# Image 3 of the first stage: one product and four low halves from GpSimd to VectorE

## The chip, the cores and the metric

The kernel runs on all 8 cores of one Trainium2 chip. Each core takes 4 of the 32 images and works alone. The time is the device time in microseconds (us) of the slowest core. Engines are named as the profile names them: PE is TensorE's matmul, PEld its weight load, DVE is VectorE, ACT is ScalarE, POOL is GpSimd, SP is SyncE, which here only issues DMAs. Each engine works through its own instruction queue in order; engines wait for each other through counting semaphores.

## The reference

The input is 32 images of 32 x 32 tokens with 64 channels. Six layers follow one another:

```python
x = window_attention(ln(x)) + x ; x = x + gelu(ln(x) @ fc1) @ fc2      # 4 heads, 8x8 windows shifted by 4
out = (x @ (W_left + W_eq)) * rowsum(x @ W_right) * sigmoid(x @ W_gate)
x = layer_norm(out @ W_out + x) * scale + bias
t = t + softmax(z z^T) z                    # z = ln(t), attention of 1024 tokens, no weights
t = t + expert_choice_ffn(ln(t))            # 32 experts, 8 tokens each
t = t + attention_qkv(ln(t))                # Wq, Wk, Wv
t = t + routed_ffn(ln(t))                   # 8 experts, 2 per token
```

The change touches the first two lines of layers only: in the code they are the stage "blocks". The third attention ("attend") starts before the blocks of the last images are done.

## The kernel before, in words

A core holds its four images, numbered 0 to 3, in `t` as 128 partitions x 8 tiles x 64 channels. Most TensorE work is done in f16 with every value split in two: the **high half** is the value rounded to f16 (ScalarE, `cut_high`, L114), the **low half** is the value less its high half (`cut_low`, L120, a subtraction of two operands in SBUF, written in f16). Both halves lie beside each other in `hl`; TensorE turns them (`turn`, L135), and VectorE or ScalarE copies the turned halves out of PSUM into `xT` (`take_turned`, L143). A layer norm is a chain: sum and centring on VectorE (L79, L85), squaring on ScalarE (L92), the sum of squares on VectorE (L98), the power -0.5 on GpSimd (L104), the product with it (`norm_apply`, L107), then the two halves.

For every image n, stage blocks has these chains, cut into numbered steps:

- `windows n 0`, `windows n 1`: the weighed values of the windows are divided by their sums (L537, L539) into `on`, and `on` is cut in halves (`co`). `merge n 0`, `merge n 1` turn it back, project it, and add it to `t` (L550).
- `wide n 0` to `wide n 9`: the second layer norm (`ln2`), four quarters of gelu (L662) and their low halves (L565), the second matmul, and the sum into `t` (L569). Then `t` itself is cut in halves (`cx`) and GpSimd adds the row of the output bias to `t` (L699).
- `gate n 0` to `gate n 8`: the second layer, from the turned `cx`; it makes `u` (L582, L587), which is cut in halves (`cu`), turned, copied and multiplied by W_out, and L593 makes the sum.
- `last n 0` to `last n 3`: its layer norm, whose apply (L111), scale (L738) and bias (L741) are GpSimd's; it ends in `t`, ready for the attention.

In the stage attend, `far n k` and `near n k` are the parts of the layer norm of image n's attention, `score n m` and `weigh n m` TensorE's matmuls for eight tiles m, `exp`, `high` and `low` what ScalarE and VectorE do between the two. `score n 0` needs image n's `xT` and a copy of it with the halves exchanged, which SP fetches by DMA (L1012). The first `weigh 0 0` uses PSUM banks that `gate 3 8` has used, and waits for it.

The order of each engine's queue is written out by hand in `ORDER`, one text per engine: an engine performs exactly these steps in exactly this order. `pool: weights c` are low halves of the experts' weights (GpSimd's at L1465, 128x1024), work that nothing near it waits for.

Of the kernel before, what the change touches and what calls it, by code (L numbers as in the profile page):

```python
# [16 lines left out]
B = IMAGES // CORES  # L17
# [102 lines left out]
def cut_low(nc, ln, n1, w, x, engine=None, n=C, high=0):  # L120

    engine = engine or nc.vector
    engine.wait_ge(ln["high"], n1)
    low = C - high
    engine.tensor_tensor(w["hl"][:, :, low:low + n], x[:, :, 0:n], w["hl"][:, :, high:high + n],  # L125
                         ALU.subtract).then_inc(ln["pair"], 1)
# [274 lines left out]
def stage_blocks(net):  # L401

    nc, sem = net.nc, net.sem
    sb = Room(nc, net.rooms["window"])
    wn, ww, wa, wg = net.wk
# [9 lines left out]
    on = sb("bl_on", [P, NT, C], F32)  # L415
# [3 lines left out]
    th, u1, u, scaled_y = (sb("bl_" + s, [P, NT, C], F32) for s in ("th", "u1", "u", "scaled_y"))  # L419
# [4 lines left out]
    ln1, ln2, ln3 = net.norms  # L424
    co, cx, cu = net.cuts
# [16 lines left out]
    t = net.t  # L442
# [2 lines left out]
    USED = slice(0, MASKED.stop)  # L445

    LAG, GAP = 3, 2

    def first(n):

        return n == 0
# [53 lines left out]
    def vector(dve):  # L505
# [23 lines left out]
        def score(n, c):  # L529
            dve.wait_ge(scored, piece_count(n, 4, c))  # L530
            nc.vector.tensor_reduce(top[:, c % 2], tiles(bank(wb + c % 2)), AX.X, ALU.max,
                                    negate=True).then_inc(maxed, 1)

        def windows(n, step):
            sums = bank(wb + 3)[:, 0:16 * (HD + 1)].rearrange("p (h e) -> p h e", e=HD + 1)
            dve.wait_ge(weighed, piece_count(n, 4, 2 * step + 1))
            nc.vector.reciprocal(rinv[:, step].unsqueeze(2), sums[:, :, HD:HD + 1]).then_inc(inverted, 1)  # L537
            dve.wait_ge(inverted, piece_count(n, 2, step))
            nc.vector.tensor_tensor(  # L539
                on[:, 4 * step:4 * step + 4].rearrange("p t (a d) -> p (t a) d", a=HEADS),  # L540
                sums[:, :, 0:HD], spread(rinv[:, step], HD),
                ALU.mult).then_inc(co["normed"] if step else divided, 1)
# [10 lines left out]
        def wide(n, step):  # L553
            if step == 0:
                dve.wait_ge(stored["x1"], n + 1)
                if not first(n):
                    dve.wait_ge(ln2["normed"], n)
                norm_sum(nc, ln2, n + 1, t[:, n], ww)
                norm_centre(nc, ln2, n + 1, t[:, n], ww)
            if step == 1:  # L560
                norm_sumsq(nc, ln2, n + 1, ww)
            if 4 <= step < 8:
                a, tok = quarter(step - 4)
                dve.wait_ge(gelued, piece_count(n, 4, step - 4))
                nc.vector.tensor_tensor(gll[:, a, tok], gel[:, a, tok], glh[:, a, tok],  # L565
                                        ALU.subtract).then_inc(gl_cut, 1)
            if step == 9:
                dve.wait_ge(ffn_out, n + 1)
                nc.vector.scalar_tensor_tensor(t[:, n], tiles(bank(fb + 1)), IWS, t[:, n],  # L569
                                               ALU.mult, ALU.add).then_inc(cx["normed"], 1)  # L570

        def gate(n, step):
            if step == 0:
                take_turned(nc, cx, n + 1, wg, bank16(gb))
            if step == 1:
                dve.wait_ge(rh_taken, n + 1)
                nc.vector.scalar_tensor_tensor(rl[:], tiles(bank(gb + 1)), IWS, rh[:],
                                               ALU.mult, ALU.subtract).then_inc(rl_taken, 1)
            if step == 4:
                dve.wait_ge(left_ready, n + 1)  # L580
                dve.wait_ge(tanhed, n + 1)
                nc.vector.scalar_tensor_tensor(u1[:], th[:], 1.0, tiles(bank(gb)), ALU.add,  # L582
                                               ALU.mult).then_inc(lefted, 1)
            if step == 5:
                dve.wait_ge(lefted, n + 1)
                dve.wait_ge(rowsummed, n + 1)
                nc.vector.tensor_tensor(u[:], tiles(bank(gb + 1)), u1[:], ALU.mult).then_inc(cu["normed"], 1)  # L587
            if step == 7:
                take_turned(nc, cu, n + 1, wg, bank16(gb + 1))
            if step == 8:  # L590
                dve.wait_ge(biased["out"], n + 1)
                dve.wait_ge(outed, n + 1)
                nc.vector.scalar_tensor_tensor(t[:, n], tiles(bank(gb)), IWS, t[:, n],  # L593
                                               ALU.mult, ALU.add).then_inc(stored["y"], 1)
# [93 lines left out]
    def gpsimd(pool):  # L688
# [29 lines left out]
        def wide(n, step):  # L718
            if step == 1:
                norm_rstd(nc, ln2, n + 1, ww, net.nhalf[:])  # L720
            if step == 2:
                norm_apply(nc, ln2, n + 1, ww, nc.gpsimd)
                cut_low(nc, ln2, n + 1, ww, ww["xn"], nc.gpsimd)
            if step == 9:
                cut_low(nc, cx, n + 1, wg, t[:, n], nc.gpsimd)
                add_row(t[:, n], t[:, n], "out")

        def gate(n, step):
# [195 lines left out]
def piece_count(n, per, k):  # L924

    return per * n + k + 1
# [963 lines left out]
def stage_route(net, d):  # L1890
# [268 lines left out]
    def tensor(pe):  # L2159
# [163 lines left out]
        blocks: gate 0 7, wide 1 4, windows 2 1, wide 1 5, gate 0 8, last 0 0, wide 1 6, wide 1 7, last 0 1, merge 2 0  # L2323
        blocks: score 3 1, wide 1 9, merge 2 1, wide 2 0, gate 1 0, wide 2 1, gate 1 1, score 3 2, score 3 3
        attend: far 0 0
        blocks: gate 1 4, gate 1 5, windows 3 0, windows 3 1, gate 1 7, gate 1 8, last 1 0
        attend: far 0 2
        blocks: merge 3 0, merge 3 1, last 1 1, wide 2 4, wide 2 5, wide 2 6, wide 2 7, wide 3 0, wide 3 1, wide 2 9
        blocks: gate 2 0, gate 2 1
        attend: near 0 4, far 1 0  # L2330
        blocks: wide 3 4, wide 3 5
        attend: far 1 2
        blocks: gate 2 4, gate 2 5, wide 3 6, wide 3 7, gate 2 7, wide 3 9, gate 2 8, last 2 0, gate 3 0, last 2 1
        blocks: gate 3 1, gate 3 4, gate 3 5
        attend: near 1 4, far 2 0
        blocks: gate 3 7, gate 3 8
        attend: low 0 1, far 2 2
# [202 lines left out]
        blocks: wide 0 1, wide 0 2, windows 1 1, wide 0 9, wide 1 1, wide 1 2, gate 0 6, windows 2 1, last 0 1  # L2540
        blocks: last 0 2, wide 1 9, last 0 3, wide 2 1, wide 2 2, gate 1 6
        pool: weights 8
        blocks: windows 3 1
        attend: far 0 3, far 0 6, near 0 2
        blocks: last 1 1, wide 3 1, wide 2 9, wide 3 2, last 1 2, last 1 3
        attend: far 1 3
        blocks: gate 2 6
        attend: far 1 6
        pool: weights 9
        blocks: wide 3 9  # L2550
        attend: near 1 2
        blocks: last 2 1, last 2 2, last 2 3, gate 3 6
        pool: weights 10
        attend: far 2 3, far 2 6
        blocks: last 3 1
# [255 lines left out]
```

## Time and profile before

| what | value |
|---|---|
| three runs, median | 391.6 us (390.79 to 392.4) |
| the profiled execution's own time | 390.59 us |
| its span on the slowest core, core 5 | 388.8 us |
| spans of the 8 cores | 384.9 to 388.8 us |
| busy over the span: PE / DVE / ACT / POOL | 300.1 / 299.0 / 280.4 / 240.8 us |
| POOL's L125 (low halves), all 30 | 128x512 or 128x504, near 1.15 us each |

The span is the time from the first instruction to the last on one core. The profiled execution's own time is 1.8 us above it. All eight cores show the same order of starts and the same waits in the stretch that is changed, moved by up to 4 us against each other. All times below are core 5's, counted from the start of its span. The last step of image 3 in stage blocks ends near 160 us.

### The profile page before, as it was taken

To read this page: it belongs to the slowest core of one execution; us is meant where nothing else is said; L and a number is where in the kernel's file an instruction comes from. 1 tells how busy PE (TensorE), PEld (TensorE's weight loads), DVE (VectorE), ACT (ScalarE), POOL (GpSimd) and SP (SyncE) were. 2 spreads that over 40 slices of the span, in tenths; PEclk is the share of its full clock that TensorE was granted. 3 is DMA by queue.
4 is the path that set the end of the run, shared out by engine and by line. 5 is a ranking of instruction groups with operands and counts; after the bars stand their busy time and mean duration, and the time that the engine had idled before them with its cause. 6 is when DMAs were issued, how large, how long until landed. Compare 5 with 4: busy or idle time off the path is not lost.

```text
span 388.8 us, 10354 instructions; the slowest of 8 cores (384.9 to 388.8 us)
## 1 busy us (share of the span) xinstructions
PE 300.1 (77%) x4296; PEld 217.5 (56%) x4296; DVE 299.0 (77%) x567; ACT 280.4 (72%) x463; POOL 240.8 (62%) x193
## 2 busy tenths in 40 slices
PE   2359888687774568898999984669999999986661
PEld 1136555354543434685876872248987888982310
DVE  6667994879768266868369897899898898779896
ACT  2345876979585387968598943538898888968983
POOL 7652362161966959657386314225479999997974
PEclk9986996999997699999899995989999999999997
DMA  5655323101100120102010100001000000000001
GB/s 141 141 116 110 106 60 74 45 19 56 58 2 2 24 59 2 29 2 81 2 29 2 30 17 0 23 7 42 3 3 15 3 16 3 2 4 0 30 27 54
DMA packets 7977, 13.97 MB, mean 36 GB/s; under 512 B 1940, under 2 KB 3289, under 8 KB 7930
## 3 DMA queue, kind: packets, MB, share of 16 engines
q1 hardware_dynamic: 5900, 8.54, 9.3%
q10 hardware_dynamic: 2030, 4.76, 4.5%
q8 instruction: 34, 0.56, 0.6%
q14 instruction: 13, 0.11, 0.1%
HBM read 6.74 MB, written 1.05 MB: 20 GB/s over the span
## 4 chain that ended last, share of the span: by engine, by line
PE 44%; DVE 21%; ACT 12%; POOL 10%; issue 7%; DMA 4%; ACTq 1%; SPq 0%; DVEq 0%
PE banks L1155 3%; PE banks L1859 3%; PE banks L1861 3%; POOL work_rstd L104 3%; PE banks L139 2%; PE banks L1832 2%; ACT f_mixed_s L2116 2%; POOL work_hl L125 2%; PE banks L835 2%; DMA su_bias_f<-in_rpb_dram 2%; PE banks L816 2%; DVE work_xT L150 2%; PE banks L1874 1%; POOL a_prl L1761 1%; PE banks L1878 1%
## 5 line engine op out<-in xcount | busy, mean ns | idle before, releaser
L1761 POOL TENSOR_TENSOR a_prl<-a_pr,a_prh 128x896 f16<-128x896 f32 x32 | 60.6, 1912 | 25.8 <-ACT a_prh L1742 25.5
L104 POOL TENSOR_TENSOR work_rstd<-work_ss,nhalf 128x8 f32<-128x8 f32 x28 | 49.2, 1757 | 41.5 <-DVE work_ss L98 41.5
L1688 DVE TENSOR_REDUCE a_nmax<-banks 128x1 f16<-128x1024 f32 x32 | 39.1, 1221 | 2.2 <-PE banks L1832 1.2
L1085 ACT ACTIVATE a_ex<-banks,shift 128x1024 f32<-128x1024 f32 x32 | 34.7, 1108 | 6.2 <-PE banks L1142 5.9
L1737 ACT ACTIVATE a_pr<-banks 128x1024 f32<-128x1024 f32 x32 | 32.3, 1022 | 7.0 <-PE banks L1861 6.2
L125 POOL TENSOR_TENSOR work_hl<-work_xn,work_hl 128x504 f16<-128x504 f32 (+1 forms) x18 | 21.2, 1176 | 22.9 <-ACT work_hl L117 22.9
L1859 PE MATMUL banks<-a_qx,a_kh 128*128 128x128 f16 x256 | 32.2, 222 | 0.4 <-DVE a_qm L1692 0.4
L1861 PE MATMUL banks<-a_qm,a_kl 128*128 128x128 f16 x256 | 32.2, 222 | 0.0
L92 ACT ACTIVATE work_sq<-held 128x512 f32<-128x512 f32 x28 | 17.6, 629 | 18.6 <-DVE held L85 9.7
L1050 DVE TENSOR_TENSOR a_exl<-a_ex,a_exh 128x1024 f16<-128x1024 f32 x20 | 26.5, 1347 | 5.0 <-ACT a_exh L1092 5.0
L1742 ACT ACTIVATE a_prh<-a_pr 128x896 f16<-128x896 f32 x32 | 29.8, 950 | 0.4
L139 PE MATMUL banks<-half_consts,work_hl 128*128 128x128 f16 x224 | 19.5, 239 | 11.8 <-POOL work_hl L125 7.6
L1141 PE MATMUL banks<-work_xT 128*128 128x512 f16 x64 | 24.5, 383 | 4.2 <-DMA a_xTb<-work_xT 1.7
L1859 PEld LDWEIGHTS banks<-a_qx,a_kh 128*128 128x128 f16 x256 | 25.3, 99 | 3.9 <-DVE a_qm L1692 2.8
L1861 PEld LDWEIGHTS banks<-a_qm,a_kl 128*128 128x128 f16 x256 | 25.5, 99 | 0.9 <-issue 0.2
L139 PEld LDWEIGHTS banks<-half_consts,work_hl 128*128 128x128 f16 x224 | 15.5, 108 | 16.9 <-issue 9.5
L1142 PE MATMUL banks<-work_xT,a_xTb 128*128 128x512 f16 x64 | 24.5, 383 | 0.0
L150 DVE COPY work_xT<-banks 128x1024 f16<-128x1024 f16 x24 | 16.4, 685 | 10.4 <-PE banks L139 10.3
L1879 PE MATMUL banks<-a_vl,a_prh 128*128 128x66 f16 x224 | 23.9, 192 | 0.0
L1878 PE MATMUL banks<-a_vh,a_prh 128*128 128x66 f16 x224 | 23.9, 194 | 0.0
L1155 PEld LDWEIGHTS banks<-xn,a_ex 128*128 128x128 f32 x192 | 23.0, 192 | 1.5 <-ACT a_ex L1085 0.5
L111 POOL TENSOR_TENSOR work_xn<-held,work_rstd 128x512 f32<-128x512 f32 x22 | 22.9, 1042 | 1.4
(281 smaller groups left out, 1127.9 us busy)
## 6 DMA issues: line engine op xcount, KB each, us to landing
staged<-in_experts_dram ACTq DMA_DIRECT2D x8, 256.0 KB, 3.8
staged<-in_experts_dram ACTq DMA_DIRECT2D x4, 512.0 KB, 3.6
tokens<-in_x_dram SPq DMA_DIRECT2D x4, 256.0 KB, 7.1
bl_qg<-qk_high SPq DMA_DIRECT2D x8, 128.0 KB, 3.2
bl_km<-qk_high SPq DMA_DIRECT2D x16, 64.0 KB, 2.9
a_xTb<-work_xT SPq DMA_DIRECT2D x8, 128.0 KB, 2.4
out_dram<-tokens SPq DMA_DIRECT2D x4, 256.0 KB, 2.1
bl_qg<-qk_low SPq DMA_DIRECT2D x4, 128.0 KB, 3.3
```

The lines of the kernel that those rows point to most:

```text
L104: nc.gpsimd.tensor_tensor(w["rstd"], w["ss"], nhalf, ALU.pow).then_inc(ln["rstd"], 1)
L125: engine.tensor_tensor(w["hl"][:, :, low:low + n], x[:, :, 0:n], w["hl"][:, :, high:high + n], ALU.subtract).then_inc(ln["pair"], 1)
L139: last = nc.tensor.transpose(bank[:, g * P:(g + 1) * P], w["hl"][:, g, 0:2 * C], ident16)
L1085: nc.scalar.activation(exps(at), ps_s[:, m % 2], ACT.Exp, bias=shift[:]).then_inc(exped, 1)
L1155: return nc.tensor.matmul(outs[ha][:, g], e[:, P * g:P * g + P], xn1[ha][:, m], start=m == 0 and g in FRESH[ha], stop=False, skip_group_ch ...
L1688: nc.vector.tensor_reduce(nmax[:, g, C:C + 1], ps_a, AX.X, ALU.max, negate=True).then_inc(maxed, 1)
L1737: nc.scalar.activation(pr[:, g % RING], ps_s[:, g % 2], ACT.Exp).then_inc(exped, 1)
L1742: nc.scalar.activation(prh[:, g % RING], pr[:, g % RING, 0:P * SPLIT], ACT.Copy).then_inc(high, 1)
L1761: nc.gpsimd.tensor_tensor(prl[:, r], pr[:, r, 0:P * SPLIT], prh[:, r], ALU.subtract).then_inc(low, 1)
L1859: nc.tensor.matmul(out, kh[h][:, keys], qx[h][:, queries], start=True, stop=False, skip_group_check=True)
L1861: last = nc.tensor.matmul(out, kl[h][:, keys], qm[h][:, queries], start=False, stop=True, skip_group_check=True)
L1878: nc.tensor.matmul(out, high_j, vh[h][:, j], start=False, stop=False, skip_group_check=True)
```

## The change

For image 3 alone, five operations go from GpSimd's queue to VectorE's: the low half of `on` (new step `windows 3 2`), the product of the second layer norm (`wide 3 2`), the low halves of that norm (`wide 3 3`), of `t` (`wide 3 10`) and of `u` (`gate 3 6`). Each new step of VectorE waits until the earlier images' count of the same semaphore is complete. GpSimd keeps `wide 3 9`, in which it now waits for VectorE's low half before it adds the row. The places in VectorE's queue:

```diff
+        def low_of_windows(n):
+            dve.wait_ge(co["pair"], n)
+            cut_low(nc, co, n + 1, wa, on[:])
...
+            if step == 2:
+                dve.wait_ge(ln2["normed"], n)
+                norm_apply(nc, ln2, n + 1, ww)
+            if step == 3:
+                dve.wait_ge(ln2["pair"], n)
+                cut_low(nc, ln2, n + 1, ww, ww["xn"])
+            if step == 10:
+                dve.wait_ge(cx["pair"], n)
+                cut_low(nc, cx, n + 1, wg, t[:, n])
...
+            if step == 6:
+                dve.wait_ge(cu["pair"], n)
+                cut_low(nc, cu, n + 1, wg, u[:])
...
             if step == 9:
-                cut_low(nc, cx, n + 1, wg, t[:, n], nc.gpsimd)
+                if n == LAST:
+                    pool.wait_ge(cx["pair"], n + 1)
+                else:
+                    cut_low(nc, cx, n + 1, wg, t[:, n], nc.gpsimd)
                 add_row(t[:, n], t[:, n], "out")
...
(VectorE's order)
-        blocks: gate 1 4, gate 1 5, windows 3 0, windows 3 1, gate 1 7, gate 1 8, last 1 0
+        blocks: gate 1 4, gate 1 5, windows 3 0, windows 3 1, windows 3 2, gate 1 7, gate 1 8, last 1 0
...
-        blocks: gate 2 0, gate 2 1
+        blocks: wide 3 2, wide 3 3, gate 2 0, gate 2 1
...
-        blocks: gate 2 4, gate 2 5, wide 3 6, wide 3 7, gate 2 7, wide 3 9, gate 2 8, last 2 0, gate 3 0, last 2 1
-        blocks: gate 3 1, gate 3 4, gate 3 5
+        blocks: gate 2 4, gate 2 5, wide 3 6, wide 3 7, gate 2 7, wide 3 9, wide 3 10, gate 2 8, last 2 0, gate 3 0
+        blocks: last 2 1, gate 3 1, gate 3 4, gate 3 5, gate 3 6
         attend: near 1 4, far 2 0
         blocks: gate 3 7, gate 3 8
...
(GpSimd's order)
-        blocks: windows 3 1
         attend: far 0 3, far 0 6, near 0 2
-        blocks: last 1 1, wide 3 1, wide 2 9, wide 3 2, last 1 2, last 1 3
+        blocks: last 1 1, wide 3 1, wide 2 9, last 1 2, last 1 3
...
-        blocks: last 2 1, last 2 2, last 2 3, gate 3 6
+        blocks: last 2 1, last 2 2, last 2 3
         pool: weights 10
```

## Rows read from the trace of the kernel before

**Rows 1.** Chain of waits, core 5: start us, us, engine and line.
```profile
113.00 0.61 DVE work_xT L150
...
123.77 3.65 POOL work_rstd L104 x2
...
131.56 1.15 POOL work_hl L125
...
147.20 1.15 POOL work_hl L125
...
156.53 1.12 POOL work_hl L125
...
160.70 1.75 PE banks L1155 x14
```

**Rows 2.** Timeline of VectorE at `windows 3 1` and `gate 1 7`: start us, us, engine, line.
```profile
112.57 0.42 DVE L539 TENSOR_TENSOR bl_on<-banks,bl_rinv 128x256 f32<-128x256 f32 x1
112.91 0.68 DVE L150 COPY work_xT<-banks 128x1024 f16<-128x1024 f16 x1
```

**Rows 3.** Timeline of ScalarE: high halves of `on`, of `t` and of `u`, image 3.
```profile
113.03 0.63 ACT L117 ACTIVATE work_hl<-bl_on 128x512 f16<-128x512 f32 x1 [0.23 <-DVE bl_on L539]
...
146.49 0.63 ACT L117 ACTIVATE work_hl<-tokens 128x512 f16<-128x512 f32 x1 [0.82 <-DVE tokens L569]
...
155.39 0.63 ACT L117 ACTIVATE work_hl<-bl_u 128x512 f16<-128x512 f32 x1
```

**Rows 4.** Groups of VectorE by line and form: low half and product, busy us, mean ns.
```profile
L125 DVE TENSOR_TENSOR work_hl<-work_xn,work_hl 128x504 f16<-128x504 f32 x2 | 1.4, 704 | 0.1
L111 DVE TENSOR_TENSOR work_xn<-held,work_rstd 128x512 f32<-128x512 f32 x2 | 1.4, 693 | 1.5 <-POOL work_rstd L104 1.5
```

**Rows 5.** Timelines of VectorE and GpSimd: operations on two SBUF operands.
```profile
93.97 0.69 DVE L85 SCALAR_TENSOR_TENSOR held<-work_sum,tokens 128x512 f32<-128x512 f32 x1
...
148.05 0.85 DVE L85 SCALAR_TENSOR_TENSOR held<-work_sum,tokens 128x512 f32<-128x512 f32 x1
...
174.87 1.96 DVE L1050 TENSOR_TENSOR a_exl<-a_ex,a_exh 128x1024 f16<-128x1024 f32 x1 [2.44 <-ACT a_exh L1092]
...
174.48 1.27 POOL L738 TENSOR_TENSOR bl_scaled_y<-work_xn,rows 128x512 f32<-128x512 f32 x1
```

**Rows 6.** Timeline of GpSimd, 127 to 160 us.
```profile
127.39 1.15 POOL L125 TENSOR_TENSOR work_hl<-tokens,work_hl 128x512 f16<-128x512 f32 x1
128.50 1.26 POOL L699 TENSOR_TENSOR tokens<-tokens,rows 128x512 f32<-128x512 f32 x1
...
144.97 2.12 POOL L1465 TENSOR_TENSOR w<-staged,w 128x1024 f16<-128x1024 f32 x1
...
148.31 1.72 POOL L699 TENSOR_TENSOR tokens<-tokens,rows 128x512 f32<-128x512 f32 x1
...
157.60 2.59 POOL L1465 TENSOR_TENSOR w<-staged,w 128x1024 f16<-128x1024 f32 x1
```

**Rows 7.** Timeline of VectorE: copies and sums queued behind the new steps.
```profile
129.74 0.69 DVE L150 COPY work_xT<-banks 128x1024 f16<-128x1024 f16 x1 [3.41 <-PE banks L139]
...
133.11 0.68 DVE L150 COPY work_xT<-banks 128x1024 f16<-128x1024 f16 x1
...
146.60 0.69 DVE L593 SCALAR_TENSOR_TENSOR tokens<-banks,tokens 128x512 f32<-128x512 f32 x1 [0.21 <-PE banks L391]
...
149.14 0.69 DVE L150 COPY work_xT<-banks 128x1024 f16<-128x1024 f16 x1 [0.24 <-PE banks L139]
...
154.99 0.68 DVE L150 COPY work_xT<-banks 128x1024 f16<-128x1024 f16 x1
...
158.36 0.69 DVE L150 COPY work_xT<-banks 128x1024 f16<-128x1024 f16 x1 [0.16 <-PE banks L139]
```

**Rows 8.** TensorE: first `score 0 0` in the timeline, then busy times, 161 to 200 us.
```profile
136.84 0.38 PE L1141 MATMUL banks<-work_xT 128*128 128x512 f16 x1 [1.22 <-issue]
...
161.00:200.00 39.00, 36.87 (x469) 30.20 (x469) 25.94 (x33) 30.22 (x35) 21.75 (x16) 0.96 0.08 22
```

More of the change, by code:

```diff
@@ L447, in stage_blocks @@
     LAG, GAP = 3, 2
+    LAST = B - 1
     def first(n):
@@ L532, in score @@
                                     negate=True).then_inc(maxed, 1)
+        def low_of_windows(n):
+            dve.wait_ge(co["pair"], n)
+            cut_low(nc, co, n + 1, wa, on[:])
         def windows(n, step):
+            if step == 2:
+                return low_of_windows(n)
             sums = bank(wb + 3)[:, 0:16 * (HD + 1)].rearrange("p (h e) -> p h e", e=HD + 1)
@@ L561, in wide @@
                 norm_sumsq(nc, ln2, n + 1, ww)
+            if step == 2:
+                dve.wait_ge(ln2["normed"], n)
[6 more added lines that the diff above has]
+                cut_low(nc, cx, n + 1, wg, t[:, n])
             if 4 <= step < 8:
```

## The prediction

> **What bounds the kernel now.** I read the page's busy times first: no engine is full over the span, so its shares decide nothing. Then I read the chain of waits, which names the work that set the end. From 122 us to 158 us it runs over GpSimd again and again: two powers, then the low halves of image 3 [rows 1]. It comes from a VectorE copy, `gate 1 7`, at 113.00, and leaves by TensorE's first `weigh 0 0` at 160.70. So the five operations that move lie beside the chain or on it, and taking them off GpSimd looks good. But VectorE's queue is in order too, and its own copies are on the same chain. So I read the timelines of VectorE, ScalarE and GpSimd step by step through 112 to 161 us, and ask at each new step what stands behind it.
>
> **Prices.** On VectorE a low half takes 0.70 us and a product 0.69 us [rows 4]; on GpSimd a low half takes 1.15 us [rows 6]. The next instruction of VectorE starts about 0.05 before the end of the last. Two of these operations cannot overlap freely. L85, which reads two SBUF operands, takes 0.69 us when GpSimd rests and 0.85 us at 148.05 [rows 5]; GpSimd's low half of 147.20 ran until 148.35 [rows 1], and 148.05 + 0.85 = 148.90 is 0.55 us behind that. GpSimd's next, L699, took 1.72 us instead of 1.26 [rows 6]. The 1024-column L1050 ends at 176.83, 1.08 us behind the end of L738 (174.48 + 1.27 = 175.75) [rows 5]. So whoever comes second starts when the first is done: a 512-column operation of VectorE ends 0.55 us behind GpSimd's, and a GpSimd operation caught behind VectorE grows by some 0.45 us.
>
> The Trainium skill (SBUF — State Buffer, "SBUF: two separate sides") says the same as a rule: VectorE with two SBUF inputs and GpSimd share one pair of ports under an exclusive lock, the later one "fully blocks". Without that rule the sum below would be the second rival's; by it, it is mine. L85 and L1050 agree with it. The skill's GPSIMD Engine Reference ("Elementwise — side-by-side cycle accounting") puts GpSimd's tensor_tensor at 1.96 times VectorE's; here it is 1.15 to 0.70, or 1.6, so by the page's ratio each move would save GpSimd as much but cost VectorE 0.59 us, 0.1 us less each.
>
> **Step 1, `windows 3 2` ahead of `gate 1 7`.** `on` is ready at 112.99 (112.57 + 0.42); ScalarE's high half takes 113.03 to 113.66 [rows 3]. VectorE therefore stands still for 0.7 us and computes the low half from 113.70; the copy of `gate 1 7`, which used to start at 112.91 without waiting [rows 2], starts at 114.36: **+1.45 us**. It is on the chain [rows 1], so the rest moves with it: sum, centring and projection of image 3, gelus, and the powers that ended at 127.42 (123.77 + 3.65) now end at 128.87. The gain, a low half that is ready at 114.4, not 114.9, buys nothing, as the copy that follows it on VectorE is later.
>
> **Step 2, `wide 3 2` and `wide 3 3` ahead of `gate 2 0`.** Before, four GpSimd operations followed the power: low half of image 2's `t`, row, product, low half; the pair was ready at 132.71 (131.56 + 1.15). Now GpSimd starts image 2's low half at 128.84 (127.39 + 1.45 [rows 6]) and holds the ports until 129.99. VectorE's product, released at 128.89, comes second and ends at 130.54; ScalarE's high half ends at 131.20. GpSimd's row, caught behind the product, runs until 131.67, so the low half ends at 132.22. The pair gains 0.5 us against before. Behind it on VectorE waits the copy of `gate 2 0`: 129.74 [rows 7] becomes 132.14, **+2.4 us**; so do `gate 2 1` and `near 0 4` (133.11) behind it. Of this a part comes back, because TensorE's turn of image 3 used to wait for the pair: after the gelus and the tanh I carry +1.5 us. The ends are +0.85 (no lock) and +2.4 (nothing comes back); 1.5 is what the order of TensorE's steps gives, as `wide 3 4` waits for `gate 2 3`.
>
> **Step 3, `wide 3 10` ahead of `gate 2 8`.** The high half of `t` ends at 147.12 + 1.5 = 148.6 [rows 3], VectorE waits for it, the low half ends at 149.3; the sum of `gate 2 8` (146.60 [rows 7]) starts at 149.2: **+2.6 us**. Then come two VectorE operations, the second being L85 at 150.65. GpSimd, released by the low half, runs its row 149.35 to 150.62 and then a low half of the attention from 150.6. It is first by some 0.05 us. If it is, L85 waits until 151.7 and the copy of `gate 3 0` (149.14 [rows 7]) starts at 152.2 (+3.0); if not, at 151.35 (+2.2).
>
> **Step 4, `gate 3 6` ahead of `near 1 4`.** The high half of `u` (155.39 to 156.02 [rows 3]) ends at 158.5 (+2.5, ScalarE's queue adds 0.3) or 159.3 (+3.3). GpSimd no longer does this low half, so it is at `weights 10` already, 2.12 us long [rows 6], from 158.2 or 159.0. It is work that nobody waits for, and it holds the ports: the low half ends at 160.85 or 161.65, where GpSimd's ended at 157.65 [rows 1]. Then `near 1 4`, sum and centring of `far 2 0` and `gate 3 7` follow: the last (158.36 [rows 7]) starts at 162.75 or 163.5, **+4.4 or +5.1**.
>
> **Step 5, `weigh 0 0`.** `score 1 0` is in front of it on TensorE and needs `near 1 4`'s copy and its DMA; behind `near 0 4` that took 136.84 - 133.79 = 3.05 us [rows 7, 8]. The copy ended at 155.67 and now ends at 161.5 or 162.3, so the scores start at 164.5 or 165.3 and `weigh 0 0` moves from 160.70 to 165.3 or 166.2: +4.6 or +5.5. TensorE is busy 36.87 of the next 39.00 us [rows 8], so nearly all goes on to the end; its 2.1 us of waits can hide under 1 us. The only cover, GpSimd's lighter queue, gives back nothing, as each thing that it now has earlier (`last 1 3`, `last 2 3`) is read by a VectorE step that comes later.
>
> **Sum.** I take +4.6: the lower race whole, or the higher one less what TensorE's waits hide. Against the profiled execution's own time: 390.59 + 4.6 = 395.2. That execution lies 1.0 us under the median, so for the median 391.6 + 4.6 = 396.2 us. The forecast's own range is +3.4 to +6.2: 395.0 to 397.8.
>
> **Rivals.** (a) *The relief wins, faster.* If VectorE came to every new step with its operand ready, the chain would be short of GpSimd's extra operations: 3.2 us at the second norm (power to pair 5.3 us before, 2.1 on VectorE: two of 0.70, a high half of 0.63), 0.5 at `t`, 0.45 and 0.5 of queueing at `u`. At most -4.6; less the first step's +1.45, -3.1: 388.5 us. For it speaks [rows 1]; against it, VectorE reached `gate 1 7` 0.8 us before the high half was ready, and at 129.7 it had a copy to do. It decides from the point at which ScalarE's high halves are ready ahead of VectorE. 0.06. (b) *Waits alone, no lock.* Step 1 stays +1.45, the pair is ready at 131.0, +0.85 goes through the gelus, `gate 2 8` +2.0, `gate 3 0` +1.5, `gate 3 7` +1.8, `weigh 0 0` +2.0: 393.6 us. For it: the new forms never ran beside a busy GpSimd in this trace; against: L1050 has the form of a low half, and waited. 0.16. (c) *Absorbed.* Half or more of it vanishes under the exponents, DMAs and POOL work of 161 to 235 us; +1.0, 392.6 us, 0.12. Against it: 36.87 of 39.00. (d) *More races lost*, at the row of `wide 3 9` or in the attention's low halves: +7, 398.6 us, 0.06. The forecast has 0.60.
>
> **Numbers.** The range that holds 8 in 10 reaches down over most of (b) and the upper part of (c), 393.0, and up to 398.4. A change under 0.5% (2.0 us) can't be told from none. Slower by more: the forecast 0.60, half of (b) 0.08, half of (c) 0.06, (d) 0.06, together 0.80. Within 0.5%: 0.08 + 0.06 = 0.14. Faster: 0.06.
>
> **What would show it.** In the profile after: the copy of `gate 1 7` some 1.45 us behind the end of `on`, not before it; VectorE's product L111 longer than 1.2 us and ending 0.55 us behind GpSimd's L125; the low half of `u` near 2.5 us long beside L1465; the first L1155 4 to 6 us later against the same core's `on`. L111 and L125 of VectorE all at 0.70 would speak for (b); a first L1155 earlier than before for (a); a late one with an unmoved end for (c).

## The result and the profile after

| | before | after |
|---|---|---|
| runs measured together, median | 391.2 us (389.36 to 392.4, 4 runs) | 396.6 us (396.01 to 399.21, 4 runs) |
| ratio, 95% interval | 1 | 1.0166 [1.0122, 1.0211] |
| profiled execution, its span | 390.59 us, 388.8 us (core 5) | 399.21 us, 397.4 us (core 1) |
| spans of the 8 cores, median | 386.3 us | 393.5 us |

The change makes the kernel slower by 5.4 us, 1.7%. The forecast was 396.2 us. Some executions run in a slower state, in which the cores of a die show a lower clock; the medians here and below are of the other executions. Later series of the kernel before gave medians of 390.3 (13 runs), 390.35 (24) and 390.03 us (27); against these the cost is 6.2 to 6.6 us. The profiled execution of after is the slowest of its four runs, so I don't explain its 8.6 us but a distance inside each core, which all eight cores show: **the mark**, from the end of image 3's `on` to the start of the first `weigh 0 0`. Before it is 160.70 - 112.99 = 47.71 us [rows 1, 2], and 47.70 to 47.74 on all cores. After it is 54.56 us on core 1 and 54.2 to 56.1 on the others. The rest, from there to the end of the span, takes 227.7 to 228.4 us before and 226.2 to 230.7 after, in the mean 228.0 both times.

VectorE's timeline of after, core 1 (start us, us, engine, line, operation, tiles, idle time before it and its releaser). These rows answer [rows 2, 5, 7]; lines have moved by up to 22: L539 is L546, L593 is L612, L699 is L718, L1155 is L1177, L1465 is L1487 (the L593 of this listing was L577).

```profile
111.70 0.42 DVE L546 TENSOR_TENSOR bl_on<-banks,bl_rinv 128x256 f32<-128x256 f32 x1
112.89 0.69 DVE L125 TENSOR_TENSOR work_hl<-bl_on,work_hl 128x512 f16<-128x512 f32 x1 [0.77 <-ACT work_hl L117]
113.50 0.68 DVE L150 COPY work_xT<-banks 128x1024 f16<-128x1024 f16 x1
...
128.68 1.56 DVE L111 TENSOR_TENSOR work_xn<-held,work_rstd 128x512 f32<-128x512 f32 x1 [1.21 <-POOL work_rstd L104]
131.07 0.85 DVE L125 TENSOR_TENSOR work_hl<-work_xn,work_hl 128x512 f16<-128x512 f32 x1 [0.82 <-ACT work_hl L117]
131.84 0.68 DVE L150 COPY work_xT<-banks 128x1024 f16<-128x1024 f16 x1
134.28 0.69 DVE L593 SCALAR_TENSOR_TENSOR bl_rl<-banks,bl_rh 128x512 f16<-128x512 f32 x1 [1.76 <-ACT bl_rh L692]
...
149.03 0.69 DVE L125 TENSOR_TENSOR work_hl<-tokens,work_hl 128x512 f16<-128x512 f32 x1 [0.83 <-ACT work_hl L117]
149.64 0.68 DVE L612 SCALAR_TENSOR_TENSOR tokens<-banks,tokens 128x512 f32<-128x512 f32 x1
...
151.08 1.61 DVE L85 SCALAR_TENSOR_TENSOR held<-work_sum,tokens 128x512 f32<-128x512 f32 x1
152.61 0.68 DVE L150 COPY work_xT<-banks 128x1024 f16<-128x1024 f16 x1
...
159.69 2.56 DVE L125 TENSOR_TENSOR work_hl<-bl_u,work_hl 128x512 f16<-128x512 f32 x1 [1.06 <-ACT work_hl L117]
...
164.09 0.68 DVE L150 COPY work_xT<-banks 128x1024 f16<-128x1024 f16 x1
```

At every new step VectorE stands still first: 0.77, 1.21, 0.82, 0.83 and 1.06 us at `windows 3 2`, `wide 3 2`, `wide 3 3`, `wide 3 10` and `gate 3 6`; copies (L150) and sums stand right behind. Four operations are longer than their 0.7 us. GpSimd's timeline of the same core says beside what:

```profile
128.54 1.15 POOL L125 TENSOR_TENSOR work_hl<-tokens,work_hl 128x512 f16<-128x512 f32 x1
129.65 1.72 POOL L718 TENSOR_TENSOR tokens<-tokens,rows 128x512 f32<-128x512 f32 x1
...
134.24 1.26 POOL L763 TENSOR_TENSOR tokens<-bl_scaled_y,rows 128x512 f32<-128x512 f32 x1
...
151.03 1.12 POOL L125 TENSOR_TENSOR work_hl<-xn,work_hl 128x512 f16<-128x512 f32 x1
...
159.58 2.12 POOL L1487 TENSOR_TENSOR w<-staged,w 128x1024 f16<-128x1024 f32 x1
```

GpSimd's low half at 128.54 ends at 129.69, VectorE's product at 130.24, 0.55 behind. The race that the prediction left open is lost by 0.05 us: GpSimd's low half starts at 151.03, L85 at 151.08, and L85 takes 1.61 us. The weights (L1487) of 159.58 end at 161.70, and the low half of `u`, started 0.11 us later, at 162.25.

TensorE's waits between 112 and 161 us show the exchange: what it waited for, us in total, times, the longest. First before, core 5, then after, core 1:

```profile
PE banks L139 <- POOL work_hl L125: 6.4, 4, 3.1
PE banks L390 <- DVE work_xT L150: 0.9, 1, 0.9
```

```profile
PE banks L390 <- DVE work_xT L150: 4.6, 3, 2.3
PE banks L139 <- POOL work_hl L125: 3.1, 1, 3.1
```

The waits for GpSimd's low halves fall by 3.3 us, and those for VectorE's copies grow by 3.7. (After is later, so its stretch ends ahead of the turn of `u`, for which TensorE waits another 2.1 us.) Such waits have a second price, in the column PEclk (granted clock, 1.00 is 2.4 GHz and 0.50 is 1.2 GHz). Stretches of 4 us: stretch, its length, busy us and instructions of PE, PEld, DVE, ACT, POOL, then PEclk, DMA share, GB/s. Before, core 5:

```profile
112.00:116.00 4.00, 2.89 (x44) 1.71 (x41) 2.48 (x5) 3.74 (x5) 2.91 (x2) 1.00 0.01 2
116.00:120.00 4.00, 1.91 (x22) 0.79 (x21) 3.16 (x9) 3.61 (x7) 2.34 (x2) 1.00 0.02 4
120.00:124.00 4.00, 1.15 (x22) 1.15 (x23) 3.96 (x7) 2.19 (x4) 2.07 (x3) 0.75 0.00 0
124.00:128.00 4.00, 1.59 (x30) 1.43 (x27) 1.63 (x3) 1.26 (x2) 4.00 (x3) 0.50 0.00 0
128.00:132.00 4.00, 3.15 (x33) 2.74 (x33) 0.69 (x1) 0.76 (x2) 3.20 (x4) 0.50 0.00 0
132.00:136.00 4.00, 2.33 (x29) 1.39 (x29) 1.29 (x2) 2.27 (x4) 3.84 (x4) 0.97 0.25 55
```

After, core 1:

```profile
112.00:116.00 4.00, 1.76 (x19) 1.22 (x20) 2.03 (x4) 1.91 (x2) 0.93 (x1) 0.68 0.01 2
116.00:120.00 4.00, 3.71 (x30) 2.17 (x29) 2.85 (x8) 3.39 (x6) 1.72 (x2) 0.50 0.02 4
120.00:124.00 4.00, 0.84 (x4) 0.10 (x2) 3.85 (x7) 3.43 (x6) 1.45 (x2) 0.93 0.00 0
...
132.00:136.00 4.00, 2.86 (x36) 2.33 (x37) 2.24 (x4) 1.62 (x2) 3.35 (x3) 0.50 0.00 0
136.00:140.00 4.00, 3.18 (x20) 1.25 (x17) 1.78 (x4) 2.62 (x5) 0.00 (x0) 0.84 0.30 66
```

Before, the clock falls between 120 and 124 us and is at 1.2 GHz until 132 us, while GpSimd's powers and low halves are the chain. After, it falls already in 112 to 116 us, when TensorE waits 2.33 us for the copy behind `windows 3 2` (0.86 before); this stretch has 0.57 to 0.71 on all eight cores and 1.00 on all eight before. It is at 1.2 GHz again in 132 to 136 us, when TensorE has image 3's wide projection to do. What that costs, and whether it is a cause, the trace alone doesn't say; the experiments on it follow.

### The profile page after: what moved, and what is told of

The parts are those of the page before. It is cut to its first block, busy times and chain, and to the rows that moved or that the text cites. A ratio compares the mean times of both kernels' runs of the same rounds, so it can differ in the third digit from the quotient of the medians.

```text
span 397.4 us, 10359 instructions; the slowest of 8 cores (391.1 to 397.4 us)
## 1 busy us (share of the span) xinstructions
PE 309.0 (78%) x4296; PEld 220.6 (56%) x4296; DVE 306.8 (77%) x572; ACT 280.1 (70%) x463; POOL 235.0 (59%) x188
## 4 chain that ended last, share of the span: by engine, by line
PE 45%; DVE 22%; ACT 14%; issue 7%; POOL 5%; DMA 4%; ACTq 1%; SPq 0%; DVEq 0%
PE banks L1177 3%; PE banks L1881 3%; PE banks L1883 3%; PE banks L139 2%; PE banks L1854 2%; ACT f_mixed_s L2138 2%; POOL work_rstd L104 2%; PE banks L857 2%; DVE work_xT L150 2%; DMA a_xTb<-work_xT 2%; DMA su_bias_f<-in_rpb_dram 2%; ACT work_hl L117 2%; PE banks L838 1%; ACT a_ex L1107 1%; PE banks L1896 1%
## 5 line engine op out<-in xcount | busy, mean ns | idle before, releaser
L125 POOL TENSOR_TENSOR work_hl<-work_xn,work_hl 128x504 f16<-128x504 f32 (+1 forms) x17 | 20.0, 1178 | 23.2 <-ACT work_hl L117 23.2
L1883 PE MATMUL banks<-a_qm,a_kl 128*128 128x128 f16 x256 | 32.2, 222 | 0.0
L1177 PEld LDWEIGHTS banks<-xn,a_ex 128*128 128x128 f32 x192 | 23.9, 197 | 1.1
L1177 PE MATMUL banks<-xn,a_ex 128*128 128x65 f32 x192 | 24.3, 280 | 0.0
L1902 PE MATMUL banks<-a_vh,a_prl 128*128 128x66 f16 x224 | 23.8, 192 | 0.0
```

The source lines that it names most:

```text
L1177: return nc.tensor.matmul(outs[ha][:, g], e[:, P * g:P * g + P], xn1[ha][:, m], start=m == 0 and g in FRESH[ha], stop=False, skip_group_ch ...
L1883: last = nc.tensor.matmul(out, kl[h][:, keys], qm[h][:, queries], start=False, stop=True, skip_group_check=True)
```

## The experiments

Theory: (1) VectorE's queue in order, each new step makes the copies behind it late; (2) the ports that VectorE's operations on two SBUF operands share with GpSimd; (3), formed on the trace of after, that TensorE's longer rest leaves its clock at 1.2 GHz for longer. Rivals: the port alone, the waits alone, and that VectorE simply has too much to do. The slowest of eight cores moves by a microsecond or two between runs of one kernel, so I go by the mark first and by the time second. Where the four other steps are back on GpSimd, `LAST = B` gives it the low half of `t` again. Diffs are cut and are against after where nothing else is said.

**E1, `on` alone.** Only `windows 3 2` is on VectorE; the other four operations are back on GpSimd.

```diff
-    LAST = B - 1
+    LAST = B
...
-        blocks: wide 3 2, wide 3 3, gate 2 0, gate 2 1
+        blocks: gate 2 0, gate 2 1
...
-        blocks: last 2 1, gate 3 1, gate 3 4, gate 3 5, gate 3 6
+        blocks: last 2 1, gate 3 1, gate 3 4, gate 3 5
...
-        blocks: last 1 1, wide 3 1, wide 2 9, last 1 2, last 1 3
+        blocks: last 1 1, wide 3 1, wide 2 9, wide 3 2, last 1 2, last 1 3
...
-        blocks: last 2 1, last 2 2, last 2 3
+        blocks: last 2 1, last 2 2, last 2 3, gate 3 6
```

> Only the low half of `on` of image 3 moves to VectorE, ahead of `gate 1 7`; the other four operations stay on GpSimd. The mark is the time from the end of image 3's `on` on VectorE to the start of TensorE's first `weigh 0 0` (47.7 us on every core before, 54.2 to 56.1 after). Theory (a VectorE that stands still for an operand delays the copy queued behind it): the copy of `gate 1 7` starts 1.4 us after the end of `on`, not 0.1 before it, and the mark grows by 1.5 to 2.0 us, as does the time (about 393 us). Rival (what counts is GpSimd's load, the delay of one copy is hidden): mark 47.7 or less, time 391 us.

Measured: 393.3 us (392.88 to 393.51), ratio 1.0079 [1.0058, 1.0099]. The mark is 51.4 to 51.9 us on seven cores and 49.9 on one: +3.8 (median of the cores), twice what step 1 was expected to cost. On the seven the copy of `gate 2 0` comes 1.7 to 2.0 us late, that of `gate 2 7` 3.6 to 3.9. No port is fought for here beyond before, so about 2 us appear between the two copies that neither (1) nor (2) explains.

**E7, `on` alone with TensorE kept busy; E9, more of it; E10, the same in the kernel before.** Matmuls with an unused result fill TensorE's gaps: in E7 8 of 128x512 between `gate 1 7` and `gate 1 8`, in E9 28 more ahead of `wide 2 8`, `gate 2 0` and `wide 3 3`, in E10 these 28 in the kernel before. The diff shows what E9 has beyond E7's eight.

```diff
+        def warm(b, k):
+            for _ in range(k):
+                nc.tensor.matmul(bank(b), net.ident16, net.ones16[:], start=True, stop=True)
...
-        blocks: wide 2 6, merge 3 1, wide 2 7, wide 2 8, gate 2 0
+        blocks: wide 2 6, merge 3 1, wide 2 7, warm 1 13, wide 2 8, warm 1 12, gate 2 0
...
-        blocks: gate 2 1, wide 3 3, gate 2 3, wide 3 4, wide 3 5
+        blocks: gate 2 1, warm 1 3, wide 3 3, gate 2 3, wide 3 4, wide 3 5
```

> The kernel with the low half of `on` alone moved (mark 51.4 to 51.9 on seven cores, 3.8 us more than before, where the wait itself explains 1.5), and eight matmuls of 128x512 added that write a free bank, in TensorE's idle time between `gate 1 7` and `gate 1 8`; their result is not used. Theory (TensorE idles 1.4 us longer, its granted clock falls to 1.2 GHz, and the steps of the chain on it take twice as long): the granted clock stays at 2.4 GHz from 108 to 120 us, the mark falls to 49.0 to 49.8. Rival (the clock is a bystander, the further 2.3 us come from queues and ports): mark still 51 or more with the clock up.

> The kernel with the low half of `on` alone moved and the eight matmuls between `gate 1 7` and `gate 1 8`, with more of the same kind (128x512, into a free bank, result unused) in TensorE's later idle stretches: 13 ahead of `wide 2 8`, 12 ahead of `gate 2 0`, 3 ahead of `wide 3 3`. With the eight alone the mark was 50.4 to 51.1 and the granted clock still fell to 1.2 GHz from 121 to 136 us. Theory (what the wait adds beyond its 1.1 to 1.5 us is TensorE at 1.2 GHz for longer): the clock stays at 2.4 GHz through 136 us and the mark falls to 48.2 to 49.6. Rival (queues and ports): mark still over 50 with the clock up.

> The kernel before with those 28 matmuls in the three later idle stretches. Theory: the granted clock, 1.2 GHz from 123 to 133 us before, stays at 2.4, the turn of `gate 2 0` takes 1.2 us and not 1.87, the mark falls from 47.7 to 46.8 to 47.2 and the time by 0.5 to 1 us. Rival (GpSimd's operations set this stretch and hide the clock): mark 47.5 or more.

Measured: E7 393.03 us (10 runs), mark 50.4 to 51.1, over the 49.8 expected. In 112 to 116 us, where E1 has 0.57 to 0.78, the clock is 1.00 on all eight cores again: the first fall comes from the wait for the copy. The copy of `gate 2 0` comes at 17.84 us behind `on`, 1.1 us later than before and 0.5 to 0.9 earlier than in E1. Then the clock falls all the same, to 0.50 from 124 to 132 us, and the mark gains only 0.7. E9 394.53 us (3 runs), 1.0115 [1.0093, 1.0137]. Its mark is 48.8 us on cores 6 and 7, which hold 1.00 from 112 to 144 us, 48.9 on core 1, and 50.0 to 52.1 on the other five, so the 48.2 to 49.6 expected came on three cores only. The columns are those of above; E1's core 2 (mark 51.5), E9's core 7, where the mark is 48.82, and E9's core 4, where it is 51.38:

```profile
128.00:132.00 4.00, 2.58 (x26) 2.33 (x27) 0.69 (x1) 0.42 (x1) 3.49 (x4) 0.50 0.00 0
132.00:136.00 4.00, 2.98 (x37) 2.41 (x35) 1.29 (x2) 1.83 (x3) 3.55 (x4) 0.50 0.07 15
```

```profile
132.00:136.00 4.00, 2.33 (x29) 1.39 (x29) 1.20 (x2) 1.90 (x3) 3.84 (x4) 1.00 0.30 68
136.00:140.00 4.00, 2.50 (x23) 1.21 (x24) 3.19 (x5) 3.77 (x7) 0.66 (x2) 1.00 0.00 2
```

```profile
132.00:136.00 4.00, 2.02 (x21) 0.83 (x18) 1.26 (x2) 3.22 (x5) 2.53 (x2) 0.96 0.32 70
136.00:140.00 4.00, 4.00 (x27) 1.72 (x25) 2.21 (x5) 2.38 (x4) 1.65 (x1) 0.61 0.00 0
```

Cores 7 and 4 of E9 run one program and have the copy of `gate 2 0` at the same 17.44 us behind `on`. Where the clock stays at 2.4 GHz, the copy of `gate 2 7` comes at 33.2 us, where it falls (PE busy 4.00 of 4.00 us at 0.61), at 35.8. So the wait of step 1 alone costs +1.1 (48.8 against 47.7), and the clock adds the rest of E1's +3.8. That is theory (3), shown on these cores.

Where the fall comes matters as well. Ahead of the copy of `gate 2 7` TensorE has the 48 matmuls L901 of `wide 3 8`, which follow a wait of 2.06 us for a low half of gelu on every core of before and of after. E1's cores 5 and 2, both at 0.50 from 124 to 136 us, with the first of these matmuls and the turn behind the last:

```profile
144.07 0.20 PE L901 MATMUL banks<-fc2h,bl_glh 128*128 128x64 f16 x1 [2.06 <-DVE bl_gll L581]
...
145.47 0.61 PE L139 MATMUL banks<-half_consts,work_hl 128*128 128x128 f16 x8
```

```profile
144.26 0.20 PE L901 MATMUL banks<-fc2h,bl_glh 128*128 128x64 f16 x1 [2.06 <-DVE bl_gll L581]
...
146.73 1.04 PE L139 MATMUL banks<-half_consts,work_hl 128*128 128x128 f16 x8
```

The clock of 144 to 148 us is 1.00 on core 5 and 0.57 on core 2; that makes 1.5 of the 1.7 us between their marks of 49.9 and 51.5. In us behind `on`, with the place of the low clock as far as it costs:

| run, core | L901 starts | copy of `gate 2 7` | low clock |
|---|---|---|---|
| before, 5 | 30.06 | 32.12 | hidden |
| E9, 7 | 31.16 | 33.22 | none |
| E9, 3 | 32.34 | 34.40 | ahead of L901 |
| E9, 0 | 31.16 | 34.32 | from L901 on |
| E9, 4 | 32.25 | 35.79 | both |
| E1, 5 | 32.20 | 34.25 | ahead of L901 |
| E1, 2 | 32.37 | 35.92 | both |
| after, 1 | 32.74 | 34.80 | ahead of L901 |
| after, 7 | 32.71 | 36.29 | both |

So there are two places: ahead of L901 it costs 1.0 to 1.2 us, from L901 on up to 1.5. Not every fall costs: E9's core 1 has 0.89 and 0.69 in the two stretches from 132 to 140 us and loses nothing. The time gains nothing: in the profiled execution the slowest core is core 4.

E10: 390.88 us, 1.0014 [0.9988, 1.0040]. With the clock at 1.00 from 108 to 144 us the mark is 47.7 on six cores, as before and as the rival said: the copy of `gate 2 0` comes 0.4 us earlier and that of `gate 2 7` at 32.11, unmoved, as GpSimd's pair sets it. In the kernel before, the low clock is hidden under GpSimd. On cores 2 and 7, though, the mark is 51.0 and 50.5, with 0.67 and 0.50 in the two stretches from 132 to 140 us on core 2. So a fall at that place costs some 3 us there too. Why the clock falls there on some cores and not on others I can't tell from these rows; that stays open. The Trainium skill (TensorE: Matmul & The Clock Gate, "Part 1: The HAM clock gate (the "warmup" mystery)") puts the granted rate down to how busy TensorE has been recently; E9's core 7 agrees, with 1.00 once its gaps are filled, and E9's core 4 shows that filling is no guarantee, with 0.61.

**E2, everything but `on`.** `windows 3 1` is back in GpSimd's order and `windows 3 2` out of VectorE's.

> The changed kernel with the low half of `on` back on GpSimd; the other four stay on VectorE. Theory: the delays add up, so the mark falls by 1.5 to 2.0 us against the changed kernel, to about 53 us, and `gate 2 0`'s copy starts 1.5 to 2 us earlier after `on`; time about 394.8 us. Rival (the later waits cover the first one): mark still 54 us or more, time 396.5 us.

Measured: 395.02 us (392.45 to 396.01), 1.0114 [1.0072, 1.0156]. The mark falls by 2.6 us in the mean (54.9 to 52.3), more than the 1.5 to 2.0 expected. It is 51.5 to 52.0 us on five cores, whose copy of `gate 2 7` comes at 31.7 to 32.2, and 53.2 to 53.4 on three, where it comes at 33.3 to 33.6. Core 0 and then core 2, columns as above:

```profile
128.00:132.00 4.00, 2.58 (x45) 1.95 (x45) 2.26 (x4) 1.51 (x2) 3.34 (x3) 0.86 0.00 0
132.00:136.00 4.00, 2.11 (x11) 0.81 (x10) 2.90 (x5) 3.48 (x7) 0.00 (x0) 1.00 0.30 66
```

```profile
128.00:132.00 4.00, 3.00 (x31) 1.95 (x30) 2.24 (x5) 1.62 (x2) 3.73 (x3) 0.50 0.00 0
132.00:136.00 4.00, 3.56 (x25) 1.52 (x23) 1.99 (x3) 2.25 (x4) 0.00 (x0) 0.54 0.30 66
```

Up to the copy of `gate 2 0` (17.71 us on both) they agree; then one has its clock back and the other not, and 1.6 us lie between them. On core 0 the second norm on VectorE is even a gain of 0.4 us at `gate 2 7`, and all of its +3.8 arises behind it, at `t` and `u`.

**E11, the norm alone, and E12, `u` alone.** Only `wide 3 2` and `wide 3 3`, and only `gate 3 6`, are on VectorE.

> Only the product and low half of image 3's second norm move to VectorE, both ahead of `gate 2 0` as in the change. Theory: the product is held by GpSimd's low half and the low half by its row, so `gate 2 0`'s copy starts 1.0 us later (17.7 after the end of `on`, 16.75 before); part of it comes back at the turn, mark 47.7 to 49. Rival (GpSimd's relief counts): mark under 47.2.

> Only the low half of `u` moves to VectorE, ahead of `near 1 4` as in the change. Theory: it waits for the high half, then for GpSimd's L763 until 43.5 after the end of `on`, and ends near 44.1, 0.6 us earlier than GpSimd's; but `near 1 4`, the sum and centring of `far 2 0` (held by `weights 10`) and `gate 3 7` follow, `gate 3 7`'s copy starts at 46.6 and not 45.4, mark 48.7 to 49.2. Rival: mark 47.2 or less.

Measured: E11 390.48 us, 1.0008 [0.9991, 1.0026]; mark 47.8 to 48.0 on six cores, 49.5 and 49.8 on two (of these core 3 has the clock at 0.50 in 132 to 136 us, where core 1 has 1.00). The copy of `gate 2 0` is 1.0 us late (17.71), that of `gate 2 7` 0.1 to 0.3 on the six: what step 2 adds comes back, as the prediction said of a part. E12 390.97 us (9 runs), 1.0038 [1.0007, 1.0070]; mark 48.9 on all cores, +1.2. E12's core 1, VectorE and then GpSimd:

```profile
153.15 0.96 DVE L125 TENSOR_TENSOR work_hl<-bl_u,work_hl 128x512 f16<-128x512 f32 x1 [1.05 <-ACT work_hl L117]
...
155.33 1.31 DVE L85 SCALAR_TENSOR_TENSOR held<-held,tokens 128x512 f32<-128x512 f32 x1
```

```profile
153.51 2.58 POOL L1487 TENSOR_TENSOR w<-staged,w 128x1024 f16<-128x1024 f32 x1
```

Here the low half of `u` comes ahead of the weights and is held only by the end of L763 before them (0.96 us for 0.69); the weights hold L85 behind it instead. The same step costs 1.2 us here and 2.26 in after (51.97 - 45.37 less 40.49 - 36.15, the copies of `gate 3 7` and `gate 3 0`, in the table further below).

**E3, the weights later; E5, the weights wait.** In E3 GpSimd's `weights 10` stands behind `far 2 3`; in E5 it stays in its place and waits until the low half of `u` is done.

```diff
-        pool: weights 10
-        attend: far 2 3, far 2 6
+        attend: far 2 3
+        pool: weights 10
+        attend: far 2 6
```

```diff
+            if c == 10:
+                pool.wait_ge(net.cuts[2]["pair"], B)
```

> The changed kernel with GpSimd's `weights 10` moved behind `far 2 3`, so that no long GpSimd operation runs when VectorE comes to the low half of `u`. Theory (the shared ports): that low half takes 0.7 us, not 2.56, and the mark falls by 1.7 to 1.9 us, to about 52.7; time about 394.7 us. Rival (the copy's DMA or the third norm binds there): low half at 0.7 us and the mark falls by under 0.5 us.

> The changed kernel, with GpSimd's `weights 10` left in its place but waiting for VectorE's low half of `u`, so that it can't hold the ports first. Theory: that low half takes 0.7 us instead of 2.56, the mark (end of image 3's `on` to the first `weigh 0 0`) falls from 54.2 to 56.1 by 1.9, to 52.3 to 54.2, and unlike with the weights moved back by a step, the rest from there to the end stays 228 us, so the time falls by 1.5 to 2 us against the changed kernel. Rival (the low half is not what sets the stretch, or the weights are late for the second layer's experts): rest grows by 1 us or more, time unchanged.

Measured: E3 397.34 us, 1.0179 [1.0153, 1.0206]; mark 51.8 to 54.1, mean 52.9, some 2 us less than after. The low half of `u` takes 0.69 us again. But the rest, behind the mark, is 229.4 us in the mean, 1.4 longer, and the time doesn't fall. E5 397.12 us, 1.0142 [1.0088, 1.0195]; mark 53.0 to 54.7, mean 53.9; the low half is free, and then L85 of `far 2 0` is caught (1.52 us). Its time, too, can't be told from after's. So the port costs 1 to 2 us at the mark; the time of the slowest core doesn't follow, against what both expectations said, but in E5 the mean core does (last table of this section).

**E4, all five on VectorE in better places; E6, with E5's wait.** Each new step stands behind the first work that doesn't need it.

```diff
-        blocks: gate 1 4, gate 1 5, windows 3 0, windows 3 1, windows 3 2, gate 1 7, gate 1 8, last 1 0
+        blocks: gate 1 4, gate 1 5, windows 3 0, windows 3 1, gate 1 7, windows 3 2, gate 1 8, last 1 0
-        blocks: wide 3 2, wide 3 3, gate 2 0, gate 2 1
+        blocks: wide 3 2, gate 2 0, wide 3 3, gate 2 1
-        blocks: gate 2 4, gate 2 5, wide 3 6, wide 3 7, gate 2 7, wide 3 9, wide 3 10, gate 2 8, last 2 0, gate 3 0
-        blocks: last 2 1, gate 3 1, gate 3 4, gate 3 5, gate 3 6
-        attend: near 1 4, far 2 0
-        blocks: gate 3 7, gate 3 8
+        blocks: gate 2 4, gate 2 5, wide 3 6, wide 3 7, gate 2 7, wide 3 9, gate 2 8, wide 3 10, last 2 0, gate 3 0
+        blocks: last 2 1, gate 3 1, gate 3 4, gate 3 5
+        attend: near 1 4
+        blocks: gate 3 6, gate 3 7
+        attend: far 2 0
+        blocks: gate 3 8
```

> All five operations on VectorE, but each placed where its operand is ready and a gap was: the low half of `on` behind `gate 1 7`, the product ahead of `gate 2 0` and its low half behind it, the low half of `t` behind `gate 2 8`, the low half of `u` and `gate 3 7` ahead of `far 2 0`. Theory (the places cost, not the engine): nothing on the chain waits, image 3's pair and `u` are ready 1 to 1.5 us earlier than before; mark 46 to 47.5 us, time 389.5 to 391 us. Rival (VectorE has no room, the ports or its own busy time cost): mark 49 us or more, time 393 us or more.

> All five operations on VectorE in their better places, and `weights 10` waits for the low half of `u`. In the kernel with the better places alone the mark was 49.6 to 51.4, and that low half took 2.57 us. Theory: the mark falls by 1.9 to about 47.8 on most cores, equal to the kernel before (47.7), time within 0.5% of before. Rival (VectorE has no room): mark over 49.

Measured: E4 392.85 us (9 runs), 1.0069 [1.0037, 1.0101], mark 49.6 to 51.4, where I expected 46 to 47.5 and its rival says 49 or more. E6 390.6 us (8 runs), 0.9992 [0.9963, 1.0021], mark 47.1 to 48.9. The low half of `u` in E4, core 2 (VectorE), the weights beside it (GpSimd), and the low half in E6, core 4:

```profile
151.66 2.57 DVE L125 TENSOR_TENSOR work_hl<-bl_u,work_hl 128x512 f16<-128x512 f32 x1 [0.46 <-ACT work_hl L117]
```

```profile
151.56 2.13 POOL L1487 TENSOR_TENSOR w<-staged,w 128x1024 f16<-128x1024 f32 x1
```

```profile
152.70 0.69 DVE L125 TENSOR_TENSOR work_hl<-bl_u,work_hl 128x512 f16<-128x512 f32 x1 [0.46 <-ACT work_hl L117]
```

One wait that orders the two engines takes 1.88 us off this operation and 2.2 off the mark in the mean (2.6 between core 4 of both, 49.75 and 47.10). E6 does the same five operations on VectorE as after and is as fast as the kernel before. So the cost of the change is where the steps stand and what GpSimd does beside them; that VectorE has too much to do is refuted. It also shows the limit: relieved of all five, and with the longest conflict gone, GpSimd gives back nothing that the end sees. Two conflicts remain in E6, at the norm's product (1.56 us) and its low half (1.42 us on seven cores).

**E8, E6 with the gate first.** `last 2 0` and `last 2 1` stand behind `gate 3 1` on VectorE and ScalarE, so that image 3's gate comes ahead of image 2's last norm.

> As the kernel with better places and waiting weights, and in addition the layer norm of image 2 (`last 2 0`, `last 2 1`) comes behind `gate 3 1` on VectorE and ScalarE, because its square and centring stood in front of image 3's gate chain. Theory: `gate 3 0`'s copy starts 1 us earlier, the mark falls by 1 to 1.2 us more, to about 46.7, time 390.3 - 1 us. Rival (image 2's norm, now later, becomes the end of the stretch): mark unchanged or rest longer than 228 us.

Measured: 392.35 us (8 runs), 1.0044 [1.0004, 1.0084], mark 49.5 to 51.2 where 46.7 was expected: slower than E6. The copy of `gate 3 0` comes 1.1 us earlier, but ScalarE, whose queue has the exponents behind it, stands 2.08 us for the centring (core 7), and `u` comes later than in E6. Its low half is then caught beside GpSimd's L760. ScalarE, GpSimd and VectorE:

```profile
150.75 0.63 ACT L92 ACTIVATE work_sq<-held 128x512 f32<-128x512 f32 x1 [2.08 <-DVE held L85]
...
155.03 1.27 POOL L760 TENSOR_TENSOR bl_scaled_y<-work_xn,rows 128x512 f32<-128x512 f32 x1
...
155.44 1.41 DVE L125 TENSOR_TENSOR work_hl<-bl_u,work_hl 128x512 f16<-128x512 f32 x1 [0.46 <-ACT work_hl L117]
```

No version beats the kernel before: E6 (0.9992), E11 (1.0008) and E10 (1.0014) equal it.

The time is that of the slowest core. The mean span of all cores, over the executions that the medians are of, is steadier. Beside the mean mark of the profiled execution:

| run | mean mark, us | mean span, us |
|---|---|---|
| before | 47.7 | 386.6 to 386.7 (three series) |
| after | 54.9 | 393.1 |
| E1, E7, E9 (`on` alone; kept busy; more) | 51.4, 50.8, 50.3 | 389.8, 388.9, 389.0 |
| E2 (all but `on`) | 52.3 | 390.4 |
| E3, E5 (weights later; weights wait) | 52.9, 53.9 | 392.7, 391.7 |
| E4, E6, E8 (better places; and wait; gate first) | 50.1, 48.0, 50.3 | 388.4, 386.6, 388.2 |
| E10, E11, E12 | 48.5, 48.3, 48.9 | 386.6, 386.6, 386.9 |

In every run but E3 the span rises over before's by 0.2 to 1.1 us less than the mark; in E3 it rises by 0.9 more. E5's four executions (390.7 to 392.1) all lie under after's four (392.7 to 393.7).

## Why the prediction was nearly right, and where not

Behind the end of `on`, before on core 5 and after on core 1:

| step | before | after | shift | predicted |
|---|---|---|---|---|
| copy of `gate 1 7` starts | -0.08 | 1.38 | +1.46 | +1.45 |
| two powers end | 14.43 | 16.46 | +2.03 | +1.45 |
| copy of `gate 2 0` | 16.75 | 19.72 | +2.97 | +2.4 |
| copy of `gate 2 7`, behind the gelus | 32.12 | 34.80 | +2.68 | +1.5 |
| sum of `gate 2 8` | 33.61 | 37.52 | +3.91 | +2.6 |
| copy of `gate 3 0` | 36.15 | 40.49 | +4.34 | +2.2 or +3.0 |
| copy of `gate 3 7` | 45.37 | 51.97 | +6.60 | +4.4 or +5.1 |
| first `weigh 0 0` | 47.71 | 54.56 | +6.85 | +4.6 or +5.5 |

**Right.** What each step adds of its own. Step 1: 1.46 for 1.45. Step 2, up to the copy of `gate 2 0`: 2.97 - 2.03 = 0.94 for 0.95, with the product at 1.56 us, 0.55 behind GpSimd's low half. Step 3: 3.91 - 2.68 = 1.23 for 1.1, then 0.43 for 0.4 in the race at L85. Step 4: 2.26 for 2.1 to 2.2, with the low half at 2.56 us. Step 5: 0.25 for 0.2 to 0.4. The rival "waits alone, no lock" is out by these durations, and by E4 against E6. "The relief wins" is out: VectorE waited at every new step. "Absorbed" is out: behind the mark, before and after take the same 228.0 us in the mean. "More races lost" is out by the rows: L718 behind `wide 3 10` took 1.27 us at 149.80, free.

**The step that failed** is step 2, in what it carries through the second norm and the gelus: +1.5, where after has +2.7 on core 1, +2.3 to +4.2 over the cores. The term was mis-sized because the sum held nothing for TensorE's clock, neither in step 1 (between the copy of `gate 1 7` and the powers 0.57 us were added where I carried 1.45 unchanged, with the clock down from 112 us on; with it up, in E7, 1.1 are left of the 1.45 at `gate 2 0`) nor in step 2 (0.50 in 132 to 136 us on core 1; on cores 2 and 7 also under the matmuls L901, another 1.3 to 1.5). What it would be with the clock up I estimate from two kinds of runs: step 1 alone is +1.1 at `gate 2 7` on E9's cores 6 and 7 (33.2 less 32.1), the norm alone -0.4 on E2's core 0 and +0.1 to +0.3 in E11, together +0.7 to +1.4 if they add up. So my 1.5 was a fair price of the waits, and 1 to 3 us of clock were missing on top. The prediction prices the new waits without a look at the granted clock of the stretch in which they come.

The first step was thus the dearest by far (+3.8 alone, E1; 2.6 taken out of after, E2), where the prediction puts step 4 first, with 2.1 to 2.2, and this one at 1.45. At the mark `u` costs 1.2 alone (E12) and the norm 0.1 to 0.3 on six cores (E11). `t` was not run by itself; in after its step and the race behind it are 1.23 + 0.43 = 1.66 us.

**Why the time still agreed.** 396.6 us lies in the range (393.0 to 398.4) and in the forecast's own (395.0 to 397.8). I took +4.6, the lower of two branches, and the higher happened: +5.5, and with the clock +6.85 on core 1 and 7.2 in the mean of the cores. The four runs of after lie 5.4 us over before's beside them, 6.2 to 6.6 over its later series, and their mean span 6.4 to 6.6 over before's. The forecast's 396.2 us came from 391.6, the median shown before, so +4.6 on a high base lands near 396.6. The sign and the mechanism of the waits and the ports were read right, that of the clock was left out; that the number is this close is in part luck, of the base and of a slowest core that moved less than the mark.

Open: why the clock falls again on some cores and not on others of one program, in E1, E9 and E10; and why E3's 2 us at the mark are lost behind it.

## What to carry to other kernels

An operation that moves to an engine with an ordered queue is priced by what stands behind it: put it behind the first work that doesn't need it, and look on the other engine for a long operation of no urgency that shares its ports; the better places were worth 4.8 us at the mark here (after to E4, 54.9 to 50.1), and one wait that keeps the two apart another 2.2 (E4 to E6). Before a wait is placed ahead of something that feeds TensorE, look at PEclk beside the chain: 1.1 us of standing still became 3.8. And an engine that is often on the chain of waits isn't a gain to be had until the work has a place elsewhere that is free at that moment; even then (E6) the chain may only pass to other work.

## What the runs showed of the hardware

- A longer wait of TensorE can be dearer than itself: 2.33 us of rest for 0.86 took the granted clock down on all eight cores in E1, and filling it (E7) kept the clock up there. One program (E9), same copies up to 17.44 us, then has 33.2 or 35.8 us and marks of 48.8 or 51.4 us by whether the granted clock stayed at 2.4 GHz; E2 shows 1.6 us of the same kind without any filling. Which cores are hit later differs, though their waits are the same, so one program has cores 1.5 to 3.3 us apart.
- The port conflict takes the form of two SBUF operands, not of VectorE beside GpSimd in general: L593 at 134.28 us, which reads one operand from PSUM, takes 0.69 us beside GpSimd's L763 (134.24, 1.26 us), while a low half started 0.1 us behind the weights takes 2.56 or 2.57 us instead of 0.69. The Trainium skill (SBUF — State Buffer, "SBUF: two separate sides") names two SBUF inputs as the condition, and both rows agree.
- The loser waits for the whole operation, whichever engine it is: GpSimd's L718 took 1.72 us behind VectorE's product instead of 1.27, and its weights 2.58 us in E12 instead of 2.12.
